# Issuing the DRAM writes of the q and k projections from ScalarE's queue instead of SyncE's

## The edit

The function that issues the six writes of a unit moves from SyncE's program to ScalarE's. ScalarE calls it at the end of step k for unit k-2, behind the copies of unit k out of PSUM and ahead of the prepared weights of that step. For the last unit, ScalarE first does its part of the front of the attention (`act_maxT`) and then issues the writes. SyncE keeps the stacks and the rows, and its waits on the writes' semaphores stay.

```diff
-            def sp_save(sp, u, par):
-                sp.wait_ge(sem("p_qparts"), u + 1)
-                sp.wait_ge(sem("p_kparts"), u + 1)
+            def act_save(act, u, par):
+                act.wait_ge(sem("p_qparts"), u + 1)
+                act.wait_ge(sem("p_kparts"), u + 1)
                 for e in range(2):
                     el = bass.ds(2 * (u - p0) + e, 1)
-                    sp.dma_start(q_dram[inst, el]..., parts[0][u % 4][:, e])...
+                    nc.scalar.dma_start(q_dram[inst, el]..., parts[0][u % 4][:, e])...
                     for lo, hi in ((0, NPART), (NPART, NCYC)):
-                        sp.dma_start(k_dram[inst, el, lo:hi]..., parts[1][u % 4][:, e, 0:hi - lo])...
+                        nc.scalar.dma_start(k_dram[inst, el, lo:hi]..., parts[1][u % 4][:, e, 0:hi - lo])...
...
             def act_body(act, k, par, there):
...
                     act_first(act, k, par, 0, "q")
                     act_first(act, k, par, 1, "k")
+                if there(2):
+                    act_save(act, k - 2, par)
                 for n in prepare.get(k - p0, []):
                     act_prepared(act, n)
...
-            def sp_body(sp, k, par, there):
-                if there(2):
-                    sp_save(sp, k - 2, par)
...
             def entrance(ph, at):
...
                 elif which == "sp":
                     at["front"](eng, which, 1)
                     run(ph, 5, 6)
+                elif which == "act":
+                    at["front"](eng, which, 0)
+                    at["front"](eng, which, 1)
+                    run(ph, 5, 6)
                 else:
                     run(ph, 5, 6)
                     at["front"](eng, which, 0)
                     at["front"](eng, which, 1)
```

More of the change, by code:

```diff
@@ L454, in pool_third @@
                                         ALU.subtract).then_inc(sem(f"p_{tag}parts"), 1)
-            def sp_save(sp, u, par):
-                sp.wait_ge(sem("p_qparts"), u + 1)
-                sp.wait_ge(sem("p_kparts"), u + 1)
+            def act_save(act, u, par):
+                act.wait_ge(sem("p_qparts"), u + 1)
+                act.wait_ge(sem("p_kparts"), u + 1)
                 for e in range(2):
                     el = bass.ds(2 * (u - p0) + e, 1)
-                    sp.dma_start(q_dram[inst, el].rearrange("a i d h t -> (a d h) i t"), parts[0][u % 4][:, e]).then_inc(sem(f"p_dram{u % 4}"), 16)
+                    nc.scalar.dma_start(q_dram[inst, el].rearrange("a i d h t -> (a d h) i t"), parts[0][u % 4][:, e]).then_inc(sem(f"p_dram{u % 4}"), 16)
                     for lo, hi in ((0, NPART), (NPART, NCYC)):
-                        sp.dma_start(k_dram[inst, el, lo:hi].rearrange("a j d h t -> (a d h) j t"),
+                        nc.scalar.dma_start(k_dram[inst, el, lo:hi].rearrange("a j d h t -> (a d h) j t"),
                                      parts[1][u % 4][:, e, 0:hi - lo]).then_inc(sem(f"p_dram{u % 4}"), 16)
@@ L530, in ahead @@
                     ln_pool(eng, nu0, 0, 4)
-            def sp_body(sp, k, par, there):
-                if there(2):
-                    sp_save(sp, k - 2, par)
-            return dict(pe=pe_body, act=act_body, dve=dve_body, pool=pool_body, sp=sp_body, first=p0, n=4, entry=entry, ahead=ahead)
+            return dict(pe=pe_body, act=act_body, dve=dve_body, pool=pool_body, first=p0, n=4, entry=entry, ahead=ahead)
         PR = HH // 2
```

## The program it belongs to

```python
x = x + 0.5 * L0_ffn(layernorm(x))
x = x + L0_attn(layernorm(x))     # 16 heads of 8, band mask
x = x + 0.5 * L0_ffn(layernorm(x))
x = x + 0.5 * L1_ffn(layernorm(x))   # blockwise FP4
x = x + L1_attn(layernorm(x))     # 16 heads of 8, causal
x = x + 0.5 * L1_ffn(layernorm(x))

# inside each attention; x is (8, 256, 128)
q = x @ Wq.T; k = x @ Wk.T; v = x @ Wv.T     # split into heads
attn = softmax(q @ k^T * scale + mask)
out = attn @ v
```

## The kernel as it stood

| what | value |
|---|---|
| median of three runs | 499.93 us |
| profiled execution, its time and span | 499.82 us, 497.4 us |
| busy: PE, DVE, POOL, ACT | 84%, 70%, 61%, 57% |
| median landing of the projection writes, by line of issue | 2.8, 2.8, 3.3 us |
| second attention: first row tile nmT starts on ACT, and lasts | 327.43 us, 0.27 us |
| second attention: SyncE issues the DMA of that row | 328.69 us |
| ACT's last work before that row tile (second half of k, unit 3) | 320.58 us, 0.63 us |

### Profiler output for the unedited kernel

One profiled execution on the slowest core, in us unless ns is written; L12 is line 12 of the kernel. 1 busy time (PEld: TensorE's weight loads), 2 busy tenths in 40 slices (PEclk: granted clock), 3 DMA queues, 4 the chain that ended last, 5 costly groups with the idle time before them and its releaser, 6 DMA issues.

```text
span 497.4 us, 11006 instructions
## 1 busy us (share of the span) xinstructions
PE 418.0 (84%) x3693; PEld 270.6 (54%) x3693; DVE 349.6 (70%) x876; ACT 284.2 (57%) x518; POOL 302.3 (61%) x575
## 2 busy tenths in 40 slices
PE   3997879999999995677779757799999999967975
PEld 1454425666666653334446535467777767534665
DVE  5768495788788852785599936775787887348982
ACT  5784414666676672737986324424557566677741
POOL 5314235877777764335899443434667677879961
PEclk9999775999999998989799859957999999989986
DMA  6001776223333100000000001694333331000001
GB/s 198 1 2 31 184 198 168 75 74 97 88 76 82 51 3 1 0 2 0 2 1 2 1 0 49 163 289 103 88 88 100 98 100 51 5 2 0 22 21 42
DMA packets 31122, 31.80 MB, mean 64 GB/s; under 512 B 4953, under 2 KB 26329, under 8 KB 31074
## 3 DMA queue, kind: packets, MB, share of 16 engines
q1 hardware_dynamic: 31074, 31.18, 23.8%
HBM read 21.30 MB, written 9.44 MB: 62 GB/s over the span
## 4 chain that ended last, share of the span: by engine, by line
PE 54%; DVE 13%; POOL 13%; issue 9%; ACT 7%; SPq 1%; DMA 1%; DVEq 0%; POOLq 0%; ACTq 0%
PE psum L643 6%; POOL hq L1353 4%; PE psum L297 3%; PE psum L597 3%; PE psum L627 3%; DVE nm L733 3%; POOL hb_v L1348 3%; PE psum L600 2%; PE psum L598 2%; PE psum L617 2%; PE psum L647 2%; PE psum L420 2%; DVE xn L232 2%; PE psum L618 2%; PE psum L285 2%
## 5 line engine op out<-in xcount | busy, mean ns | idle before, releaser
L692 ACT ACTIVATE h_sb<-psum 128x1024 f32<-128x1024 f32 (+1 forms) x128 | 110.7, 914 | 51.3 <-PE psum L618 26.7
L733 DVE TENSOR_REDUCE nm<-psum 128x2 f32<-128x512 f32 x128 | 82.0, 685 | 13.8 <-PE psum L598 12.8
L736 DVE TENSOR_REDUCE nm<-psum 128x3 f32<-128x384 f32 x128 | 65.6, 551 | 9.8 <-PE psum L604 8.7
L702 POOL TENSOR_TENSOR h_sb<-h_sb,bandw 128x512 f32<-128x512 f32 x48 | 61.0, 1271 | 0.0
L238 POOL TENSOR_TENSOR rstd<-veps,mhalf 128x4 f32<-128x4 f32 (+1 forms) x29 | 27.1, 933 | 44.5 <-DVE veps L224 43.6
L643 PE MATMUL psum<-h_sb,v_b 128*32 128x256 f32 x512 | 42.5, 404 | 4.6 <-POOL h_sb L702 4.1
L706 POOL TENSOR_SCALAR_AFFINE_SELECT h_sb<-h_sb 128x512 f32<-128x512 f32 x64 | 40.8, 637 | 0.0
L597 PE MATMUL psum<-kst,qst 72*128 72x256 bf16 x128 | 35.4, 294 | 4.0 <-DVE nm L733 3.2
L770 DVE RECIPROCAL rsum<-psum 128x16 f32<-128x16 f32 x32 | 8.2, 257 | 39.7 <-PE psum L659 39.7
L600 PE MATMUL psum<-kst,qst 72*128 72x128 bf16 x128 | 30.3, 236 | 6.6 <-DVE nm L736 5.3
L598 PE MATMUL psum<-kst,qst 72*128 72x256 bf16 x128 | 35.3, 292 | 0.0
(11 more groups left out here) (248 smaller groups left out, 1170.5 us busy)
## 6 DMA issues: line engine op xcount, KB each, us to landing
qst<-q_dram SPq DMA_DIRECT2D x96, 96.0 KB
kst<-k_dram SPq DMA_DIRECT2D x96, 96.0 KB
q_dram<-q_parts SPq DMA_DIRECT2D x16, 192.0 KB, 2.8
k_dram<-k_parts SPq DMA_DIRECT2D x16, 192.0 KB, 2.8
k_dram<-k_parts SPq DMA_DIRECT2D x16, 128.0 KB, 3.3
x<-in_L_attn_x SPq DMA_DIRECT2D x4, 256.0 KB, 4.6
out_x<-x SPq DMA_DIRECT2D x4, 256.0 KB, 2.3
pk<-in_packed SPq DMA_DIRECT2D x1, 689.5 KB, 6.1
```

The costliest lines, as they stand in the source:

```text
L692: nc.scalar.activation(pexp[p][:, :, 0:w], psum[:, 4 + 2 * (p % 2):6 + 2 * (p % 2), 0:w], ACT.Exp, scale=scale).then_inc(sem("a_exp"), 1)
L702: ins = nc.gpsimd.tensor_tensor(wide, wide, bandw[:].unsqueeze(1).unsqueeze(1).to_broadcast([P, 2, 2, P]), ALU.mult)
L733: nc.vector.tensor_reduce(nm[slot % 2][:, HEAD[h]], bank[e].rearrange("p (t k) -> p t k", t=2), AX.X, ALU.max, negate=True).then_inc(sem(" ...
L736: nc.vector.tensor_reduce(nm3[slot % 2][:, HEAD[h]], bank[e][:, 0:3 * P].rearrange("p (t k) -> p t k", t=3), AX.X, ALU.max, negate=True).t ...
```

## A guess before measuring

The prediction took a serial chain from projection through DRAM write and stack to shifted scores to bound the entrances. Plus 4 us (second attention) and about 4.5 us (first) made plus 8.5 us, so 508.5 us, range 504 to 512 us.

## On the chip

The kernel now needs 1.9% more time.

The changed kernel takes 509.85 us (median of 10 runs) where the kernel before takes 500.03 us (median of 10 runs beside it). The ratio is 1.0186, with a 95% interval of 1.014 to 1.0233: slower by about 9 us. The profiled execution took 511.92 us, with a span of 509.8 us.

The account below looks back on a forecast made before the run.

Parts of the forecast that it names:

- The place in ScalarE's program makes unit 0 late: At both entrances: unit 0's writes start behind ScalarE's last copy of unit 2, 7.0 and 5.7 us later than on SyncE.
- From the first write to the first stack, 6.3 us: Second attention: the first stack follows the first write by 6.3 us, so stacks stand at 319.8 us instead of 314.14.
- The slack of perhaps 1 us: Second attention: the first scores, at 319.48 us, had perhaps 1 us of slack before late stacks would move them.
- the forecast of 4 to 5 us for the scores: Second attention: the first scores move by 4 to 5 us because the stacks come later.
- ScalarE needs 3.0 us per unit: ScalarE's issue of a unit's writes takes 3.0 us ahead of its later copies, assuming SyncE's 1.5 us per half unit.
- The row saves 1.0 us: Second attention: the row no longer waits behind SyncE's writes (ready 327.70, issued 328.69 us), saving 1.0 us.
- Unit 3's writes ahead of the first exponential, 0.5 us: Second attention: issuing unit 3's writes ahead of the first exponential costs about 0.5 us.
- 4 us forecast: Second attention: the sum of the moved scores, the row's saving and unit 3's writes, plus 4 us.
- First attention, plus 4.5 us, by the prepared weights: First entrance: issuing units 0 and 1 delays unit 3's copies and the prepared weights, moving scores and maxima about 4.5 us.
- Nothing gives it back: Behind the entrances, the attention loop is paced by TensorE and the maxima, so none of the loss is recovered.

## Afterwards

### Why the prediction was right, and where its terms were off

The time, 509.85 us against 508.5 us predicted, lies in the range. The main cause is the place of the writes of units 0 and 1 in ScalarE's program, and it acts by another route in each attention. In the second, unit 0 is written behind ScalarE's last copy of unit 2, so the stacks come late: the first scores began 3.85 us later, and of a loss of 4.15 us only 0.8 us was left with unit 0's writes put back on SyncE's queue. In the first, ScalarE's time for issuing comes last: TensorE waited 3.42 us for the prepared weight keffT, which ScalarE copied 4.85 us later than in an unchanged first attention at the same clock. (That is the run with the second attention alone changed, with 21.10 us from the last PSUM copy of unit 2 to the first exponential; the profile of before has 22.83 us there, since it ran its last projection at 1.2 GHz.) The changed kernel took 25.86 us. Of this loss of 4.76 us, 2.2 us was left with unit 0's writes put back, behind the issue of unit 1's.

- **The place in ScalarE's program makes unit 0 late.** Right. SyncE began to write it 5.05 us before ScalarE's last copy of unit 2 began in the second attention (307.81 and 312.86 us); ScalarE did it 0.06 us after (317.36 and 317.30 us). The prediction took the end of that copy, but the queue issues while the copy still runs, so 5.7 us was really 5.1 us. With the lateness alone, SyncE doing the writes, TensorE waited for the stacks in both attentions (named by the profile in the first, inferred in the second), and the kernel was 1.0172 times as long.
- **From the first write to the first stack, 6.3 us.** Mis-sized: 5.13 us after (317.36 to 322.49 us), which is also what the first attention took before the change (47.54 to 52.67 us). The stacks began 3.9 us later in relation to that copy, not 5.7 us. The slack of perhaps 1 us was not there either: the scores moved by 3.85 us. The two errors cancel in part, so that the forecast of 4 to 5 us for the scores came near is partly luck.
- **ScalarE needs 3.0 us per unit.** About right for unit 0, too small for unit 1: 3.2 us and 4.2 us of issue, of which 2.65 and 3.63 us left ScalarE idle. It issues no faster than SyncE: 0.39 us for the first q write of unit 0 and 1.09 us for two k writes in the second attention, against 0.42 and 1.04 us. The Trainium skill (DMA: Bandwidth & Descriptors, section "Issuing engines are not separate DMA queues") says that starting DMAs on several engines only saves the sequencer's time for starting them, and that this time is usually small relative to the DMA. The runs agree with both: SyncE, freed of the writes, sent the row 0.96 us sooner, and one write took about 0.5 us to issue (3.2 us for six) against a median landing of 3.5 to 3.7 us. It cost time here because six issues in a row held up ScalarE's copies.
- **The row saves 1.0 us.** Right: it left 0.03 us after its tile was ready (336.09 and 336.12 us), 0.99 us before the change.
- **Unit 3's writes ahead of the first exponential, 0.5 us.** Too small: ScalarE idled 3.56 us for them before the table load, and from row to exponential it took 4.82 us instead of 3.66 us, 1.2 us more. This made up for the scores, which moved less than forecast: the second attention lost 4.15 us against 4 us forecast.
- **First attention, plus 4.5 us, by the prepared weights.** Right in size and route: 4.76 us against the unchanged stretch at the same clock. Unit 0's issue was to delay the copies of unit 3 by about 2 us, and unit 1's 3.0 us to stand ahead of the weights. Against the unchanged stretch unit 3's last PSUM copy came 1.78 us later and keffT another 3.07 us. Of the 3.07 us, 1.0 us came from the longer issue of unit 1, which was not foreseen; with unit 0's writes put back that issue took 3.23 us and not 4.21 us.
- **Nothing gives it back.** Right: the last two stretches, 149.4 us in both kernels, did not move.
- **The granted clock was left out.** The two profiles differ by 12.4 us, and 3.5 us of that are not the entrances' 8.9 us. Lower clocks cost the changed kernel's execution 3.8 us behind the second entrance and 1.7 us between the two, and that of before 1.7 us in its first entrance. The 3.8 us did not come back when the second attention alone was changed (15.76 us for the stretch, against 15.61 us before and 19.42 us in the changed kernel), but the stretch was as long as in the changed kernel in three of the five experiments, in one of them with no write moved. What sets it stays open; the ratio of 1.0186, about 9.3 us, is met by the entrances' 8.9 us alone.

### What to carry to other kernels

A DMA that is moved to a compute engine's queue takes a place in that engine's program and, as here with 2.65 to 3.64 us of idle ScalarE per six writes, its time: look first at what stands ahead of it there, then at what stands behind it. Where two routes end in the same wait, test each alone and each put back, since here neither the sum of the two (4.2 and 2.45 us, against 4.76 us) nor the engine that the profile names last told what the change costs. Before two profiles are compared by stretches, compare the duration of equal matmuls in them, as a difference in the granted clock of one execution hid 1.7 us and added 3.8 us here.

### What the runs showed that was not expected

- ScalarE's queue begins to issue 0.06 us after the start of the copy ahead of it, and the issue of two k writes grew from 1.1 us to 1.91 us while SyncE issued its stacks at the same time. SyncE's own stack issues grew there from 0.36 us to 0.93 us. With unit 0's writes put back on SyncE's queue, the stacks were all issued by 59.46 us, before unit 1's writes began, and the pairs of unit 1's k writes took 1.08 and 1.12 us. Two queues at once are not the only case: before the change, SyncE alone took 1.53 us (62.11 us) and 1.79 us (331.63 us) for such a pair. The Trainium skill (DMA: Bandwidth & Descriptors, section "Rules for kernel authors") says that spreading DMAs over issuing engines does not help bandwidth, as they share the same 16 DMA engines. The longer issues are in keeping with that, as the profile's DMA share was 1.04 to 1.11 during them, but a pair that took 1.05 us (330.00 us, before the change) had 1.03, so what lengthens an issue is not shown.
- The wait that the profile put down to v_all ended 0.80 us before the scores began; the stack, whose landing the profile does not list, is inferred to have been the last.
